# Keys and values of the second attention computed in the first experts' stage and kept in memory

## The chip, the cores and the metric

The kernel runs on one core of a Trainium2 chip. The metric is the time of one execution on the device in microseconds; lower is better. It stands as the median of three runs.

## The reference, cut to what matters

Sixteen batches of 256 tokens of width 256 pass through four layers, each added to its input `x`. The change touches the third layer and the place in the second where its keys and values are now made.

```python
x = x + attention_0(norm(x), ctx)
x = x + experts_0(norm(x))      # 8 experts, 2 for each token
K = ctx @ Wk.T + bk             # 16 batches of 120 context rows, 16 heads of 16
V = ctx @ Wv.T + bv
Q = norm(x) @ Wq.T + bq
x = x + softmax(mask(Q @ K.T / 4)) @ V @ Wo.T + bo
x = x + experts_1(norm(x))      # 32 experts, 4 for each token, and a shared one
```

K and V depend on the context alone. They need nothing that a layer before has computed.

## The kernel before

The program is four phases one after another, with a barrier of all engines between them: `phase_attend`, `phase_experts`, `phase_heads` and `phase_moe`. In each, every engine has its own written-out instruction stream, and semaphores order them. The order within a stream is given by the helper `unrolled` (L88): each part has a stage and a place, batch t does its stage k in step t + k, and within a step the engine takes its parts by rising place. An engine takes its stream strictly in order, so a part that waits holds back all behind it.

**Experts' phase.** It begins with routing. VectorE builds a one-hot table and counts with two matmuls of TensorE (L908, L909), then works through a long chain of small steps to each token's slot (L1057 to L1091), and builds one-hot tiles `in_lo` in four chunks (L1096). TensorE turns each chunk into the list of tokens of each expert (L915), GpSimd gathers their rows (L898), TensorE turns them over (L926), ScalarE and VectorE split them into a high and a low part (L999, L1131), and only then the first matmul of the first expert can run (L939). The split of the first expert's weights (L973 on ScalarE, L1106 on VectorE) is done during the routing. TensorE has next to nothing to do until then.

**Heads' phase (the second attention).** Per batch, by step and place:
- TensorE: `turn_x` (1.3), `queries` (3.3, 4.3), `keys` (4.5, L1352), `values` (5.4, L1358) and `scores(0)` (7.4, L1391 and L1397), all in stage 2; the other scores and the turning of the probabilities (`turn`, L1409) in stage 3; `attend` (L1424), `inverse_sums` (L1439) and `project` (6.3, 7.2, L1450) in stage 4; `turn_x3` (6.2, L1462) in stage 5; `gates` and `prefix` (5.6, L1479) of the next layer's router in stage 6.
- ScalarE: exponentials with their sums (L1533, four per part), the copy of the turned probabilities (`keep`, L1543), and the copies of queries, output and input.
- VectorE: the maxima (`peaks`, L1725), `spread_k` (6.2 and 6.3, L1715), which adds the bias to the keys and spreads them over two masked copies `kd`, `values` (6.4, L1706), both norms, the mixing of the first experts' rows, and the router's chain of about 25 small steps, with the copy of the prefix `pfx` (5.7, L1833) among them.
- SyncE loads the context of each batch, with a wait for the matmuls that read the buffer's last contents.

`turn_x3` waits for `pf_done` of the batch before, that is for VectorE's copy of the prefix at L1833, since both use the bank `ps_w`. `scores(0)` of the next batch stands behind it on TensorE, after `project(0)`, `turn(6)` and `project(1)`. `turn(n)` waits for ScalarE's exponentials n and for its copy `keep(n - 1)`, as there is one bank `ps_p`:

```python
pe.wait_ge(S["exp_done"], (t.n * NG + n + 1) * HPB)
wait(pe, S["pt_done"], t.n * NG + n)
...
wait(pe, S["pf_done"], t.n)      # turn_x3
```

## Time and profile before

| | us |
|---|---|
| median of three runs (1144.42 to 1148.35) | 1145.94 |
| the profiled execution's own time | 1152.54 |
| its span, first to last instruction | 1150.2 |
| experts' phase, first instruction to first of the next phase | 268 to 550 |
| heads' phase | 550 to about 966 |

The profiled execution is 6.6 us above the median, of which 2.3 us lie outside its span. The page of the profile gives the busy share of each engine over the whole span: TensorE 77%, VectorE 74%, ScalarE 51%, GpSimd 37%. These are means over four phases with different limits, so they say little of any one of them. The share of a phase is read from the view of busy time by stretches, and which engine waits for which from the view of waits and the order of time.

### The profile page before, as it was taken

The page shows a single profiled execution, that of the slowest core. Times are in us where ns is not written, and L with a number is a line of the kernel's source. Part 1 is how long each engine was busy: PE and PEld are TensorE (multiplying, and loading weights), DVE is VectorE, ACT ScalarE, POOL GpSimd, SP SyncE. Part 2 cuts the span into 40 slices and gives each one's busy share as a digit, 9 for nine tenths or more (in the row PEclk, how much of TensorE's full clock was granted, in tenths as well). Part 3 has the DMA queues.
Part 4 walks back from the last instruction along what each step waited for, and adds up shares of the span by engine and source line. Part 5 has one row for each costly group of instructions (what it writes and reads, how often), then busy time and mean ns, then how long its engine had stood idle before and what let it go on. Part 6 is the DMA issues. An engine that isn't in the chain of part 4 may idle for free. (4 is left out here: it accounts for less than half of the span.)

```text
span 1150.2 us, 22299 instructions
## 1 busy us (share of the span) xinstructions
...
## 2 busy tenths in 40 slices
...
GB/s 217 79 127 119 159 159 159 134 67 119 83 61 128 129 129 129 129 129 29 92 46 38 38 99 72 58 60 50 53 47 14 21 23 81 195 177 184 149 152 331
DMA packets 96771, 122.62 MB, mean 107 GB/s; under 512 B 15493, under 2 KB 83316, under 8 KB 94500
## 3 DMA queue, kind: packets, MB, share of 16 engines
...
## 5 line engine op out<-in xcount | busy, mean ns | idle before, releaser
L1533 ACT ACTIVATE h_pr<-h_ps_s,h_mx 128x120 f32<-128x120 f32 x512 | 178.9, 374 | 34.2 <-DVE h_mx L1725 33.1
L1325 POOL DMA_INDIRECT rows_d<-h_row,h_dest x128 | 128.7, 1006 | 137.1 <-DVE h_dest L1869 101.1
L1995 POOL DMA_INDIRECT sums_d<-m_yo,m_tok x64 | 102.5, 1601 | 43.0 <-ACT m_yo L2078 17.5
L1533 ACT ACTIVATION_READ_ACCUMULATOR h_pr<-h_ps_s,h_mx 128x1 f32 x512 | 112.6, 220 | 0.0
L898 POOL DMA_INDIRECT e_xg_all<-xn_d,e_tok_of x40 | 43.4, 1085 | 187.6 <-DVE e_yo L1161 144.7
L1725 DVE TENSOR_REDUCE h_mx<-h_ps_s 128x4 f32<-128x480 f32 x128 | 81.1, 646 | 38.2 <-PE h_ps_s L1397 37.9
L1008 ACT ACTIVATE e_hid_all<-e_ps_f,e_b 128x616 f32<-128x616 f32 x64 | 49.8, 778 | 90.0 <-PE e_ps_f L939 53.7
L1314 POOL DMA_INDIRECT h_yg<-y_d,h_slots x64 | 62.4, 975 | 84.2 <-DVE h_wts L1582 63.5
L954 PE MATMUL e_ps_y<-e_fc_hi,e_hid_hi 128*128 128x256 f32 (+1 forms) x320 | 92.3, 288 | 0.5 <-DVE e_fc_lo L1122 0.5
L1409 PE MATMUL h_ps_p<-consts,h_pr 128*120 128x128 f32 x512 | 81.0, 281 | 12.7 <-ACT h_pt L1543 11.9
L954 PE MATMUL e_ps_y<-e_fc_hi,e_hid_lo 128*128 128x256 f32 (+1 forms) x320 | 89.4, 279 | 0.0
L954 PE MATMUL e_ps_y<-e_fc_lo,e_hid_hi 128*128 128x256 f32 (+1 forms) x320 | 89.4, 279 | 0.0
L1543 ACT ACTIVATE h_pt<-h_ps_p 120x512 f32<-120x512 f32 x128 | 79.6, 622 | 4.6 <-PE h_ps_p L1409 3.0
L939 PE MATMUL e_ps_f<-e_xt_hi,e_fc_hi 128*128 128x308 f32 x256 | 78.4, 306 | 0.9 <-DVE e_xt_lo L1131 0.9
L939 PE MATMUL e_ps_f<-e_xt_lo,e_fc_hi 128*128 128x308 f32 x256 | 78.6, 307 | 0.0
L939 PE MATMUL e_ps_f<-e_xt_hi,e_fc_lo 128*128 128x308 f32 x256 | 78.5, 307 | 0.0
L1409 PEld LDWEIGHTS h_ps_p<-consts,h_pr 128*120 128x120 f32 x512 | 56.0, 139 | 34.3 <-ACT h_pr L1533 17.9
L382 POOL TENSOR_TENSOR a_wc_lo<-a_wc,a_wc_hi 128x512 fp32r<-128x512 f32 x16 | 20.6, 1285 | 149.3 <-ACT a_wc_hi L584 77.6
L1397 PE MATMUL h_ps_s<-h_kd,h_q_sb 32*128 32x240 f32 x512 | 70.0, 391 | 0.0
L954 PEld LDWEIGHTS e_ps_y<-e_fc_hi,e_hid_hi 128*128 128x128 f32 (+1 forms) x320 | 59.0, 184 | 1.1 <-DVE e_hid_lo L1141 0.5
L954 PEld LDWEIGHTS e_ps_y<-e_fc_hi,e_hid_lo 128*128 128x128 f32 (+1 forms) x320 | 59.2, 185 | 0.0
L954 PEld LDWEIGHTS e_ps_y<-e_fc_lo,e_hid_hi 128*128 128x128 f32 (+1 forms) x320 | 59.0, 184 | 0.0
...
## 6 DMA issues: line engine op xcount, KB each, us to landing
...
sums_d<-a_zeros SPq DMA_DIRECT2D x34, 256.0 KB, 3.3
...
m_part<-sums_d SPq DMA_DIRECT2D x32, 256.0 KB, 6.5
...
a_x_in<-in_x SPq DMA_DIRECT2D x16, 256.0 KB, 2.8
```

What stands on the lines that cost most here:

```text
L898: pool.indirect_dma_start(xg[t.p][:, c, :], None, xn1_d, bass.IndirectOffsetOnAxis(ap=tok_of[:, n:n + 1], axis=0)).then_inc(gathered[t.p], 16)
L939: mm = pe.matmul(ps_f[m % 2][:, n, 0:HALF0], l[:, k, m * P:(m + 1) * P], r[t.p][:, k, n * HALF0:(n + 1) * HALF0], start=i == 0, stop=i == ...
L954: mm = pe.matmul(ps_y[q][0:used(c), 0:D], l[:, m, c * P:c * P + used(c)], r[:, m, :], start=i == 0, stop=i == 3 * CH - 1)
L1008: act.activation(hid[m % 2][:, 0:USED0].rearrange("p (n s) -> p n s", n=2), ps_f[m % 2][:, :, 0:HALF0], ACT.Gelu, bias=b1[t.p][:, m:m + 1] ...
L1314: pool.indirect_dma_start(yg[t.p][:, c, :], None, y0_d, bass.IndirectOffsetOnAxis(ap=slots[t.p][:, c:c + 1], axis=0)).then_inc(yin[t.p], 16)
L1325: pool.indirect_dma_start(rows_d, bass.IndirectOffsetOnAxis(ap=dest[t.n % 3][:, n:n + 1], axis=0), row[t.n % 3][:, n // TOP1, :], None, bo ...
L1397: mm = pe.matmul(ps_s[m % 4][:, c * HPR * CTX:(c + 1) * HPR * CTX], q_sb[t.p][rows, c, s * P:(s + 1) * P], kd[t.p][rows, c].rearrange("p h ...
L1409: mm = pe.transpose(ps_p[0:CTX, h * P:(h + 1) * P], pr[n % 4][:, h, :], ident)
L1533: act.activation(pr[n % 4][:, h, :], ps_s[n % 4][:, h * CTX:(h + 1) * CTX], ACT.Exp, bias=mx[n % 4][:, h:h + 1], accum_out=sums[t.p][:, s, ...
L1543: act.activation(pt[t.p][:].rearrange("p (c r) i -> p c r i", c=DC)[:, :, g * HPR:(g + 1) * HPR, s * P:(s + 1) * P], ps_p[0:CTX, :].rearra ...
L1725: ve.tensor_reduce(mx[n % 4][:], ps_s[n % 4][:, 0:HPB * CTX].rearrange("p (h j) -> p h j", h=HPB), AX.X, ALU.max, negate=True).then_inc(S[ ...
L1995: pool.indirect_dma_start(sums_d[t.p], bass.IndirectOffsetOnAxis(ap=tok[t.q][:, c:c + 1], axis=0), yo[t.q][:, c, :], None, compute_op=ALU. ...
```

## The change

The keys and values of all 16 batches are computed at the start of the experts' phase. TensorE does seven batches of them while VectorE works on the slots, one between each two chunks of the token lists, and six behind the last chunk. ScalarE, instead of VectorE, moves them out of PSUM, in six pieces a batch (four for the two masked copies of the keys with the bias, two for the values), and SyncE writes them to two new tensors in memory, `kd_d` and `vm_d`, 240 KB a batch each. The values' bias comes in through one more matmul, whose operands GpSimd prepares at the start of the kernel. ScalarE's split of the first expert's weights now stands behind all 16 batches; the copy `total` on VectorE is gone, and `fc1_hi` has one buffer instead of two. In the heads' phase, `keys`, `values` and `spread_k` are gone, four small loads too; SyncE loads `kd` and `vm` of each batch instead of its context, and `scores(0)` and `attend(0)` wait for these loads.

```diff
+        kd_d = nc.dram_tensor("kd_d", (BATCH, P, DC, HPR, CTX), F32).ap()
+        vm_d = nc.dram_tensor("vm_d", (BATCH, CTX, HEADS, 2 * HD), F32).ap()
...
+                sp.dma_start(bv[0:1, :], a["bv"]).then_inc(s_bv, 16)
+                sp.dma_start(bv[BO_LO:BO_LO + 1, :], a["bv"]).then_inc(s_bv, 16)
...
+            pool.tensor_scalar(ones_two[:], zeros[0:BO_LO + 1, 0:P], 1.0, None, ALU.add).then_inc(s_two, 1)
+            pool.wait_ge(s_two, 1)
+            pool.tensor_copy(bv_both[:], zeros[0:BO_LO + 1, :]).then_inc(s_two, 1)
...
+            pool.tensor_tensor(bv_both[BO_LO:BO_LO + 1, :], bv[BO_LO:BO_LO + 1, :], bv_hi[BO_LO:BO_LO + 1, :], ALU.subtract).then_inc(s_two, 1)
+            pool.wait_ge(s_two, 6)
...
+    KV_FIRST = 7
...
-        total = sb("total", [P, NT * E0], F32)
         ran = sb("ran", [P, NT * E0], F32)
         ones_nt = sb("ones_nt", [P, NT], F32)
-        before = sb("before", [P, NT * E0], F32)
+        before = ran
...
+        y_all = sb("y_all", [P, 4, D], F32)
+        wk, wv = y_all[:, 0:DC], y_all[:, DC:2 * DC]
+        bk, kmask, bkm = sb("bk", [P, DC], F32), sb("kmask", [P, HPR], F32), sb("bkm", [P, DC, HPR], F32)
+        ct = [sb(f"ct{i}", [P, DC, CTX], F32) for i in range(3)]
+        kd, vm = two("kd", [P, DC, HPR, CTX], F32), two("vm", [CTX, HEADS, 2 * HD], F32)
...
-        fc1_hi, fc2_hi = two("fc1_hi", [P, DC, HID0], F32R), two("fc2_hi", [P, HC0, D], F32R)
+        fc1_hi, fc2_hi = sb("fc1_hi", [P, DC, HID0], F32R), two("fc2_hi", [P, HC0, D], F32R)
...
+        def kv_bank(b):
+            return ps_f[b // 2 % 2][:, b % 2, :]
...
+            def load_context(b):
+                wait(sp, ct_ld[b % 3], b // 3 * 16)
+                wait(sp, kv_ps, b - 2)
+                sp.dma_start(ct[b % 3][:], a["ctx_t"][b]).then_inc(ct_ld[b % 3], 16)
+            def store_kv(b):
+                sp.wait_ge(k_done, (b + 1) * DC * HPR)
+                sp.dma_start(kd_d[b], kd[b % 2][:]).then_inc(k_st[b % 2], 16)
+                sp.wait_ge(v_done, (b + 1) * 2)
+                sp.dma_start(vm_d[b], vm[b % 2][:]).then_inc(v_st[b % 2], 16)
+            for dst, src in ((bk[:], a["bk"]), (wk, a["wk_t"]), (wv, a["wv_t"])):
+                sp.dma_start(dst, src).then_inc(kv_par, 16)
+            for b in range(3):
+                load_context(b)
+            load_up(At(0, 0, 0))
+            load_down(At(0, 0, 0))
+            for b in range(BATCH):
+                if b + 3 < BATCH:
+                    load_context(b + 3)
+                store_kv(b)
+            def load_later_up(t):
+                if t.n > 0:
+                    load_up(t)
+            def load_later_down(t):
+                if t.n > 0:
+                    load_down(t)
+            unrolled(sp, [[(0, load_later_up), (5, load_later_down)], [(6 + c, store(c)) for c in range(ST)]], E0)
...
+            def keys_values(b):
+                if b == 0:
+                    pe.wait_ge(kv_par, 3 * 16)
+                pe.wait_ge(ct_ld[b % 3], (b // 3 + 1) * 16)
+                wait(pe, k_done, (b - 3) * DC * HPR)
+                wait(pe, v_done, (b - 3) * 2)
+                to = kv_bank(b)
+                for o in range(DC):
+                    for k in range(DC):
+                        pe.matmul(to[:, o * CTX:(o + 1) * CTX], wk[:, k, o * P:(o + 1) * P], ct[b % 3][:, k, :],
+                                  start=k == 0, stop=k == DC - 1)
+                pe.matmul(to[0:CTX, D:2 * D], ones_two[:, 0:CTX], bv_both[:], start=True, stop=False)
+                for k in range(DC):
+                    mm = pe.matmul(to[0:CTX, D:2 * D], ct[b % 3][:, k, :], wv[:, k, :], start=False, stop=k == DC - 1)
+                mm.then_inc(kv_ps, 1)
...
+            for b in range(KV_FIRST):
+                keys_values(b)
             for c in range(NT // CHUNK):
+                if c:
+                    keys_values(KV_FIRST + c - 1)
...
+            for b in range(KV_FIRST + NT // CHUNK - 1, BATCH):
+                keys_values(b)
...
-                    wait(act, f_ps, (t.n - 1) * CH)
-                    act.activation(fc1_hi[t.p][:, k, :], fc1[:, k, :], ACT.Copy).then_inc(w_hi, 1)
+                    wait(act, f_ps, t.n * CH)
+                    act.activation(fc1_hi[:, k, :], fc1[:, k, :], ACT.Copy).then_inc(w_hi, 1)
                 return part
+            def keys(b):
+                act.wait_ge(kv_ps, b + 1)
+                wait(act, k_st[b % 2], b // 2 * 16)
+                for o in range(DC):
+                    for h in range(HPR):
+                        act.activation(kd[b % 2][:, o, h, :], kv_bank(b)[:, o * CTX:(o + 1) * CTX], ACT.Identity,
+                                       bias=bkm[:, o, h:h + 1], scale=kmask[:, h:h + 1]).then_inc(k_done, 1)
+            def values(b):
+                wait(act, v_st[b % 2], b // 2 * 16)
+                for odd in range(2):
+                    act.activation(vm[b % 2][:, odd::2, odd * HD:(odd + 1) * HD],
+                                   kv_bank(b)[0:CTX, D:2 * D].rearrange("p (h x) -> p h x", x=HD)[:, odd::2, :],
+                                   ACT.Copy).then_inc(v_done, 1)
+            act.wait_ge(kv_prep, 3 + 2)
+            for b in range(KV_FIRST - 2):
+                keys(b)
+                values(b)
+            act.wait_ge(s_is, 1)
+            act.activation(in_hi[:, :, 1, :], is_hi, ACT.Copy, scale=consts[:, K_P:K_P + 1]).then_inc(s_row, 1)
+            for b in range(KV_FIRST - 2, BATCH):
+                keys(b)
+                values(b)
...
-            act.wait_ge(s_is, 1)
-            act.activation(in_hi[:, :, 1, :], is_hi, ACT.Copy, scale=consts[:, K_P:K_P + 1]).then_inc(s_row, 1)
...
+            for i in range(2):
+                ve.memset(vm[i][:], 0.0).then_inc(kv_prep, 1)
+            ve.wait_ge(kv_par, 3 * 16)
+            ve.wait_ge(kv_prep, 1)
+            for o in range(DC):
+                ve.tensor_scalar(bkm[:, o, :], kmask[:], bk[:, o:o + 1], None, ALU.mult).then_inc(kv_prep, 1)
             ve.wait_ge(s_pre, 1)
             ve.wait_ge(s_own, 2)
-            link(ve.tensor_copy(total[:], ps_y[1][:]))
+            total = ps_y[1]
...
-            for dst, src in ((wk[:], a["wk_t"]), (wv[:], a["wv_t"]), (wq[:], a["wq_t"]), (wo[:], a["wo_t"]),
-                             (bq[:], a["bq"]), (bk[:], a["bk"]), (bv[:], a["bv"].partition_broadcast(P)),
+            for dst, src in ((wq[:], a["wq_t"]), (wo[:], a["wo_t"]), (bq[:], a["bq"]),
                              (bo[0:1, :], a["bo"]), (bo[BO_LO:BO_LO + 1, :], a["bo"]), (gate_w16[:], a["gate_w"]),
                              (gate_b[:], a["gate_b"].partition_broadcast(P))):
                 sp.dma_start(dst, src).then_inc(S["par"], 16)
 
-            def load(t):
-                wait_apart(sp, loaded[t.p], t.h * 16, gate)
-                wait_apart(sp, S["k_ps"], t.n - 1, gate)
-                wait_apart(sp, S["v_ps"], t.n - 1, gate)
-                sp.dma_start(ct[t.p][:], a["ctx_t"][bass.ds(t.n, 1)].rearrange("a p k j -> (a p) k j")).then_inc(loaded[t.p], 16)
+            def load_keys(t):
+                wait(sp, k_in[t.p], t.h * 16)
+                wait(sp, S["s_ps"], (t.n - 1) * NG)
+                sp.dma_start(kd[t.p][:], kd_d[t.n]).then_inc(k_in[t.p], 16)
+            def load_values(t):
+                wait(sp, v_in[t.p], t.h * 16)
+                wait(sp, S["o_ps"], t.n - 1)
+                sp.dma_start(vm[t.p][:], vm_d[t.n]).then_inc(v_in[t.p], 16)
...
-                           [(0, load)],
-                           [],
+                           [(5.5, load_keys)],
+                           [(3, load_values)],
...
-            def keys(t):
-                pe.wait_ge(loaded[t.p], (t.h + 1) * 16)
-                wait(pe, S["ot_done"], t.n - 1)
-                wait(pe, S["kd_done"], t.n * DC)
-                wait(pe, S["v_done"], t.n * 2)
-                for o in range(DC):
-                    for k in range(DC):
-                        mm = pe.matmul(ps_kv[:, o * CTX:(o + 1) * CTX], wk[:, k, o * P:(o + 1) * P], ct[t.p][:, k, :],
-                                       start=k == 0, stop=k == DC - 1)
-                mm.then_inc(S["k_ps"], 1)
-            def values(t):
-                for k in range(DC):
-                    mm = pe.matmul(ps_kv[0:CTX, D:2 * D], ct[t.p][:, k, :], wv[:, k, :], start=k == 0, stop=k == DC - 1)
-                mm.then_inc(S["v_ps"], 1)
...
-                            pe.wait_ge(S["kd_done"], (t.n + 1) * DC)
+                            pe.wait_ge(k_in[t.p], (t.h + 1) * 16)
...
-                        pe.wait_ge(S["v_done"], (t.n + 1) * 2)
+                        pe.wait_ge(v_in[t.p], (t.h + 1) * 16)
...
-                later = min(t.n + 2, BATCH)
-                wait(pe, S["kd_done"], later * DC)
-                wait(pe, S["v_done"], later * 2)
+                wait(pe, S["ot_done"], t.n)
...
-                           [(1.3, turn_x), (3.3, queries(0)), (4.3, queries(1)), (4.5, keys), (5.4, values), (7.4, scores(0))],
+                           [(1.3, turn_x), (3.3, queries(0)), (4.3, queries(1)), (7.4, scores(0))],
...
-            def values(t):
-                ve.wait_ge(S["v_ps"], t.n + 1)
-                wait(ve, S["o_ps"], t.n - 1)
-                for odd in range(2):
-                    ve.tensor_tensor(vm[t.p][:, odd::2, odd * HD:(odd + 1) * HD],
-                                     ps_kv[0:CTX, D:2 * D].rearrange("p (h x) -> p h x", x=HD)[:, odd::2, :],
-                                     bv[0:CTX, :].rearrange("p (h x) -> p h x", x=HD)[:, odd::2, :], ALU.add
-                                     ).then_inc(S["v_done"], 1)
-            def spread_k(c):
-                def part(t):
-                    ve.wait_ge(S["v_ps"], t.n + 1)
-                    wait(ve, S["s_ps"], (t.n - 1) * NG)
-                    ve.scalar_tensor_tensor(kd[t.p][:, c], ps_kv[:, c * CTX:(c + 1) * CTX].unsqueeze(1).to_broadcast([P, HPR, CTX]),
-                                            bk[:, c:c + 1], kmask[:].unsqueeze(2).to_broadcast([P, HPR, CTX]),
-                                            ALU.add, ALU.mult).then_inc(S["kd_done"], 1)
-                return part
...
-                           [(6.2, spread_k(0)), (6.3, spread_k(1)), (6.4, values), (7.9, peaks(0))],
+                           [(7.9, peaks(0))],
```

## Rows read from the trace of the kernel before

**Rows 1.** Busy time by stretch: span in us, busy us (x instructions) of PE, PEld, DVE, ACT, POOL, granted clock, DMA share, GB/s
```profile
661.70:872.10 210.40, 202.16 (x1542) 141.69 (x1541) 189.62 (x700) 185.37 (x821) 116.50 (x116) 1.00 0.22 60
```

**Rows 2.** DVE in order of time: start us, us, engine, line, operation; spreading of keys
```profile
661.65 0.84 DVE L1715 SCALAR_TENSOR_TENSOR h_kd<-h_ps_kv,h_bk,h_kmask 128x240 f32<-128x240 f32 x2
...
872.05 0.84 DVE L1715 SCALAR_TENSOR_TENSOR h_kd<-h_ps_kv,h_bk,h_kmask 128x240 f32<-128x240 f32 x2
```

**Rows 3.** Waits from 640 to 850 us: engine and line, for whom: us, times, longest
```profile
ACT h_pr L1533 <- DVE h_mx L1725: 18.4, 10, 1.9
...
DVE h_mx L1725 <- PE h_ps_s L1397: 12.7, 19, 2.7
...
PE h_ps_w L1462 <- DVE h_pfx L1833: 6.1, 10, 0.7
```

**Rows 4.** One batch of the loop in order of time, 705 to 724 us
```profile
704.56 0.48 DVE L1706 TENSOR_TENSOR h_vm<-h_ps_kv,h_bv 120x128 f32<-120x128 f32 x2
...
705.66 0.57 PE L1391 MATMUL h_ps_s<-h_causal_bf,h_ident_bf 128*128 128x480 bf16 x2
...
715.09 1.08 PE L1397 MATMUL h_ps_s<-h_kd,h_q_sb 32*128 32x240 f32 x8
...
716.20 0.66 DVE L1725 TENSOR_REDUCE h_mx<-h_ps_s 128x4 f32<-128x480 f32 x1 [0.28 <-PE h_ps_s L1397]
...
718.61 1.12 PE L1352 MATMUL h_ps_kv<-h_ct,h_wk 128*128 128x120 f32 x8
...
721.16 1.03 PE L1358 MATMUL h_ps_kv<-h_wv,h_ct 128*120 128x256 f32 x4
721.46 0.61 ACT L1543 ACTIVATE h_pt<-h_ps_p 120x512 f32<-120x512 f32 x1
...
723.14 0.22 DVE L1833 COPY h_pfx<-h_ps_w 128x64 f32<-128x64 f32 x1
...
723.50 0.63 PE L1462 MATMUL h_ps_w<-consts,h_row 128*128 128x128 f32 x4 [0.67 <-DVE h_pfx L1833]
```

**Rows 5.** Busy time by stretch, columns as in rows 1: TensorE around changes of its clock
```profile
587.43:590.84 3.41, 1.31 (x11) 0.89 (x9) 1.41 (x4) 3.41 (x16) 2.50 (x4) 1.00 0.33 87
590.84:597.67 6.83, 6.83 (x24) 5.01 (x23) 2.03 (x6) 3.93 (x18) 0.49 (x1) 0.50 0.14 36
...
601.08:604.49 3.41, 1.76 (x13) 1.14 (x14) 2.36 (x9) 3.41 (x19) 0.00 (x0) 1.00 0.13 36
...
911.69:915.11 3.42, 3.42 (x10) 2.51 (x11) 1.13 (x5) 1.75 (x9) 0.98 (x1) 0.51 0.02 5
...
718.60:723.50 4.90, 4.24 (x34) 3.37 (x34) 4.70 (x20) 4.83 (x23) 2.39 (x3) 1.00 0.41 101
```

**Rows 6.** Routing of the experts' phase in order of time
```profile
272.72 2.00 ACT L973 ACTIVATE e_fc_hi<-e_fc 128x1024 fp32r<-128x1024 f32 x2 [2.30 <-DMA e_fc<-in_fc_t]
...
273.87 0.63 PE L909 MATMUL e_ps_y<-e_hot_bf,ones_bf 128*128 128x512 bf16 x1
...
300.51 0.20 DVE L1100 SCALAR_TENSOR_TENSOR e_tok_of<-e_tok 128x40 uint32<-128x40 f32 x1
300.63 2.35 DVE L1106 TENSOR_TENSOR e_fc_lo<-e_fc,e_fc_hi 128x1024 fp32r<-128x1024 f32 x2
...
310.88 0.85 DVE L1131 TENSOR_TENSOR e_xt_lo<-e_ps_x,e_xt_hi 128x256 fp32r<-128x256 f32 x2 [7.90 <-ACT e_xt_hi L999]
...
314.73 0.62 PE L939 MATMUL e_ps_f<-e_xt_hi,e_fc_hi 128*128 128x308 f32 x1 [0.94 <-DVE e_xt_lo L1131]
```

**Rows 7.** DMA issues of the whole run: output<-input, queue, count, size of one, median us to landing
```profile
x_res<-a_x SPq DMA_DIRECT2D x16, 256.0 KB, 2.4
```

**Rows 8.** Start of the heads' phase in order of time
```profile
554.70 0.43 SPq L1280 DMA_DIRECT2D h_gate_b<-in_gate_b  x1
...
557.91 0.22 DVE L1595 TENSOR_SCALAR h_ones_two<-h_zeros_two 33x128 fp32r<-33x128 f32 x1 [3.80 <-DMA h_gate_b<-in_gate_b]
...
579.47 0.84 ACT L1521 ACTIVATE h_q_sb<-h_ps_w,h_bqs 128x256 f32<-128x256 f32 x2 [3.87 <-PE h_ps_w L1374]
...
582.85 0.56 PE L1391 MATMUL h_ps_s<-h_causal_bf,h_ident_bf 128*128 128x480 bf16 x2 [1.03 <-DVE h_kd L1715]
```

More of the change, by code:

```diff
@@ L30 @@
 HPB = 4
+HPR = 32 // HD
 GROUPS = HEADS // HPB
@@ L765, in phase_experts @@
         "logits", "top2", "exp2", "w_own", "slot_own", "xn1_d", "y0_d"))
+    ones_two, bv_both, kd_d, vm_d = (env[k] for k in ("ones_two", "bv_both", "kd_d", "vm_d"))
     NT = TOP0 * TILES
     CHUNK = NT // 4
+    KV_FIRST = 7
     ctx = ExitStack()
@@ L825, in phase_experts @@
         hid_hi, hid_lo = sb("hid_hi", [P, HC0, SLOTS0], F32R), sb("hid_lo", [P, HC0, SLOTS0], F32R)
-        ys = two("ys", [P, D], F32)
-        yo = two("yo", [P, D], F32)
+        ys, yo = [y_all[:, i] for i in range(2)], [y_all[:, 2 + i] for i in range(2)]
         ps_x = [ctx.enter_context(nc.psum_tensor(f"e_ps_x{i}", [P, 512], F32)) for i in range(2)]
@@ L838, in phase_experts @@
              "y_ps ys_done yt_done yo_done w2_ld w2_hi w2_lo").split())
+        kv_par, kv_prep, kv_ps, k_done, v_done = (sem(n) for n in ("kv_par", "kv_prep", "kv_ps", "k_done", "v_done"))
+        ct_ld = [sem(f"ct_ld{i}") for i in range(3)]
+        k_st, v_st = [sem("k_st0"), sem("k_st1")], [sem("v_st0"), sem("v_st1")]
         gathered = [sem("gathered0"), sem("gathered1")]
@@ L937, in up @@
                         for k in range(DC):
-                            for l, r in ((fc1_hi[t.p], xt_hi), (fc1_hi[t.p], xt_lo), (fc1_lo, xt_hi)):
+                            for l, r in ((fc1_hi, xt_hi), (fc1_hi, xt_lo), (fc1_lo, xt_hi)):
                                 mm = pe.matmul(ps_f[m % 2][:, n, 0:HALF0], l[:, k, m * P:(m + 1) * P],
@@ L1173, in phase_heads @@
     w_own, slot_own, y0_d, rows_d, x3t_all = (env[k] for k in ("w_own", "slot_own", "y0_d", "rows_d", "x3t_all"))
+    ones_two, kd_d, vm_d = (env[k] for k in ("ones_two", "kd_d", "vm_d"))
     NC = HALVES * TOP0
```

62 lines of the change are left out of this document (34 added, 28 removed).

## The prediction

> **What bounds the kernel now.** I read the stages first, then the loop of the heads' phase, where work is taken away, then the routing, where it is put. In the loop TensorE is busy 202.2 of 210.4 us [rows 1], which looks like a bound: 96%. VectorE is busy 189.6 and ScalarE 185.4. Ten batches take 872.05 - 661.65 = 210.4 us [rows 2], so one takes 21.04.
>
> The busy share doesn't say what sets these 21.04 us; the waits do [rows 3]. Three of them come back in every batch: `turn_x3` on TensorE waits 0.6 us for VectorE's copy of the prefix, VectorE's maxima wait for scores (twice), and the first exponential waits 1.84 us for the first maximum. Followed round once, they close a ring [rows 4]. (a) TensorE works without a break worth naming from the start of `scores(0)` at 705.66 to the end of the scores that begin at 715.09, at 716.17: 10.5 us. (b) VectorE, which had waited 0.28 us for these, goes from 716.20 without a wait to the end of the prefix copy, 723.36: 7.2 us. (c) TensorE, idle 0.67 us, starts `turn_x3` at 723.50 and comes to the next `scores(0)` at 705.66 + 21.1 = 726.76: 3.3 us. Sum with the two hand-overs 21.1, the batch. So the ring sets the pace, and it has next to no slack.
>
> Now where the removed work lies. `keys` (718.61) and `values` (721.16) are on TensorE during (b), when it isn't in the ring. `spread_k` and `values` of VectorE (0.84 + 0.48 us, beginning at 703.80, one batch before the row at 724.90) stand behind the prefix copy, that is beside (c), where VectorE then waits about 1 us for the scores anyway (12.7 us in ten batches [rows 3], less the 0.28 at 716.20). **None of the removed work is in the ring.**
>
> **The change part by part.** *Loop, work removed.* TensorE loses 1.06 us (keys, until the next scores) and at most 1.03 (values) a batch [rows 4], VectorE 1.2. By the ring that is worth 0: what is late next is the prefix copy, as before. Bounds: 0, and 1.9 a batch if TensorE were the bound. I take 0.
>
> *Loop, clock.* What TensorE is left with during (b) is little. From 718.60 to 723.50 it is busy 4.24 of 4.90 us now [rows 5]. Without keys and values 2.2 us stay: the last scores (1.0), two turnings of probabilities (0.5 each) and the prefix (0.2). It can't spread out further, since the second turning waits for ScalarE's copy that ends at 721.94 [rows 4], and ScalarE has no gap there. TensorE would be idle from about 720.3 to 722.0 and from 722.5 to 723.5. The trace shows what such stretches do to the granted clock. After a stretch with 1.31 us busy of 3.41 (38%) it stood at 0.50, the 1.2 GHz level, for 6.83 us, with TensorE busy all the time; after one with 1.76 us busy (52%) it stayed at 2.4 GHz [rows 5]. The stretch after the change has 2.2 of 4.9, 45%, and half of that time goes to scores that use 32 rows of the array, with idle time in the rest. I take it that the clock falls in most batches, about when (c) begins. Another low stretch, at 911.69, lasted 3.4 us [rows 5], so a fall costs half of 3.4 to 6.8 us on the path, 1.7 to 3.4, as (c) and (a) are dense TensorE work. Some of the low time can lie before 723.5 and cost nothing. I take 2.4 a batch, for the 12 batches (of 16) whose step has the prefix copy in it: +29 us, bounds 0 (it never falls) and 3.4 x 15 = 51. This term decides the sign.
>
> The Trainium skill ("TensorE: Matmul & The Clock Gate", section "A second HAM failure mode: psum-queue depth-cycling") says that short idle times between groups of matmuls can be frequent enough to make the clock swing. By that rule the term is well above 0, and the trace agrees with its low stretch at 590.84.
>
> *Loop, loads.* The load of `kd` is issued one step, about a batch, before its scores; SyncE's queue holds it behind the store of the router's input, which ends its wait at the end of a step. 256 KB land in 2.4 us [rows 7], so with 19 us to go nothing waits: 0, upper bound 2 us at the start.
>
> *Routing.* TensorE's work a batch at 2.4 GHz: keys 1.06, values 0.9 to 1.03 [rows 4], the bias matmul, which the trace doesn't show, 0.1 to 0.5 (0.56 us is the pair at 705.66): 2.15. From the end of the counting matmuls at 274.5 [rows 6], 16 batches take 34.4 us, the first three microseconds at 1.2 GHz cost 1.5 and the four chunks about 2.6, which ends at 313.0. Ten batches and the chunks are done at about 300.5 to 301, where the last chunk is done now (300.51), so the list is not late: it is hidden behind VectorE's chain, and stays so while the first batches keep their pace. Six batches, 12.9 us, come after it; they cover the gathers. ScalarE, 1.6 us behind, has its last pieces out at 314.6 and only then splits the first expert's weights, 2.00 us to 316.6; VectorE's part (2.35 us, half of it overlapped) ends at 318.0. Then the five turnings, 314.73 - 310.88 = 3.85 us [rows 6], and the first expert's matmul starts at 321.8 instead of 314.7: **+7.1 us**, the rest of the phase the same. Lower bound +5: the split overlaps better. Upper: two buffers and a store of 240 KB between uses. A piece is 128x120 and takes about 0.25 us (two of 128x256 take 0.84 [rows 8]), so keys take 1.0, then the store 2.4 [rows 7], 3.4 for two batches, below 4.3; if the store takes twice as long under this load it is 5.8, 0.75 a batch more, +12: +19 in all.
>
> *Start of the heads' phase.* Four loads fewer ahead of the last parameter (554.70, waited for until 557.91 [rows 8]), 0.47 us of queue each: -1.9. The first scores start at 582.85, after the wait for `kd`, though the queries are done at 580.31: -2.5. Together -4.4, bounds -2.5 (TensorE's clock may be low there for longer) and -6.
>
> *Hidden.* GpSimd's six small operations at the start of the kernel and SyncE's two extra loads (some 3.5 and 0.9 us) lie before GpSimd's first operand is needed; VectorE's memsets fall in its wait for the counting matmuls; the single `fc1_hi` waits for matmuls that VectorE's half of the split already waits for. 0 each, 1 at most if the cover is short.
>
> **Sum.** -4.4 + 7.1 + 29 - 1 (keys on the path in the second step) = +30.7 on the profiled execution's 1152.5 (span 1150.2), so 1183. That execution is 6.6 us over the median; for the median of 1145.9 it makes 1176.6, say 1176.
>
> **The rivals.**
> 1. *The clock holds, the ring stays.* For it: TensorE's stretch of 1.76 us of 3.41 kept it, and 45% is between that and 38%. Against: the idle time is in two blocks right before (c). It gives -4.4 + 7.1 = +2.7: 1149, from 1142 (+5, -6, -3 of gaps closed) to 1163 (with the slow stores, +19).
> 2. *TensorE is the bound, and the work taken off it is time won: faster.* Place: (b). For it: 96% busy, more than any other engine [rows 1]. Against: it waits 0.67 us for the prefix in every batch, so it has slack exactly there. It decides if the start of (c) follows from TensorE's order and not from VectorE. Price: -1.9 x 12 = -23, with the rest -20: 1126.
> 3. *The routing is paced by its stores, and the clock falls less:* +19 and some 1.2 a batch, 1175; within the forecast's range, no case of its own.
>
> The skill ("Perfetto Trace Analysis", section "Identifying the Most-Contended Engine") warns that matmul busy time is no good measure of TensorE's headroom and takes weight loads' share instead. Here that is 141.7 of 210.4 us, 67% [rows 1], below both other engines, so by it rival 2 falls away and rival 1 keeps its 1149.
>
> **How the numbers follow.** A difference under 0.3%, 3.4 us, is about what a measurement of this kernel can't tell from none. Forecast, falling clock: 0.55, range 1157 to 1195 (1.2 to 3.4 a batch, with +5 to +14 of routing). Rival 1: 0.25, of which 0.13 within 0.3%, 0.10 slower, 0.02 faster. Rival 2: 0.18. The rest, 0.02, slower. So faster 0.20, same 0.13, slower 0.67. The range for 8 in 10 takes the forecast's and rival 1's, 1143 to 1195; it leaves out rival 2.
>
> **What would show each step right or wrong.** In the profile after: the granted clock of the heads' loop below 1.00, with low stretches about each `turn_x3` and the projections at twice their time, and a batch of about 23.5 us; rival 1 shows a clock of 1.00 and 21.1, rival 2 about 19.2. `turn_x3` still waits for the prefix copy, now 1 us or more. L939 starts near 322; the token list is done at 301 give or take 1. The first `scores(0)` comes about 28 us after the first parameter load of the phase, 4.4 less than now. I'm wrong if the loop's clock stays at 1.00, or if the batch gets shorter than 20.5 us.

## The result, and the profile after

The median goes from 1147.14 to 1195.93 us (four runs each): **4.3% slower, ratio 1.043 [1.036, 1.050]**. The profiled execution after took 1197.37 us with a span of 1195.5, so its span is 45.3 over the 1150.2 of before. The prediction was 1176, from 1143 to 1195: right in the sign, short by 20 us, and 0.9 us outside its range.

The loop of the heads' phase first, as in [rows 1, 2]. VectorE adds the projection to the residual once a batch; nine batches lie between these two rows of the kernel after:

```profile
704.28 0.68 DVE L1827 TENSOR_TENSOR x_res<-h_ps_o,x_res 128x512 f32<-128x512 f32 x1
...
918.99 0.68 DVE L1827 TENSOR_TENSOR x_res<-h_ps_o,x_res 128x512 f32<-128x512 f32 x1
```

That is 214.71 / 9 = 23.86 us a batch, against 21.04. The windows view after, with the columns of [rows 1]: the nine batches, the 4.90 us that end where `turn_x3` starts, the low stretch about it in this batch and in the next, and what lies between the two:

```profile
704.28:918.99 214.71, 192.89 (x1280) 129.77 (x1278) 160.05 (x592) 166.30 (x739) 104.51 (x105) 0.86 0.23 63
738.05:742.95 4.90, 2.73 (x23) 1.75 (x22) 4.69 (x22) 4.80 (x23) 0.00 (x0) 0.92 0.10 26
742.40:749.20 6.80, 6.38 (x19) 4.51 (x19) 3.29 (x16) 4.10 (x18) 2.82 (x3) 0.51 0.02 4
766.30:773.10 6.80, 6.35 (x19) 4.51 (x19) 3.26 (x16) 4.07 (x17) 2.84 (x3) 0.51 0.03 6
749.20:766.30 17.10, 15.12 (x126) 9.91 (x123) 14.49 (x51) 14.43 (x66) 9.22 (x10) 0.99 0.32 91
```

Each of these batches has one stretch of 6.8 us at 1.2 GHz (clock 0.51 over the two windows shown) and is at 2.4 GHz for the rest. The stretch starts at 742.2 in the first of them, 0.7 us ahead of `turn_x3`. TensorE's own work fell by two matmul groups, yet its busy time is 192.89 / 9 = 21.4 us a batch, over the 20.2 of before: less work lasts longer. One batch after in order of time shows what the low stretch covers:

```profile
741.80 0.72 PE L1513 MATMUL h_ps_p<-consts,h_pr 128*120 128x128 f32 x4 [1.76 <-ACT h_pt L1645]
...
742.58 0.22 DVE L1912 COPY h_pfx<-h_ps_w 128x64 f32<-128x64 f32 x1
...
742.95 1.08 PE L1564 MATMUL h_ps_w<-consts,h_row 128*128 128x128 f32 x4 [0.42 <-DVE h_pfx L1912]
...
744.68 2.07 PE L1552 MATMUL h_ps_o<-h_wo,h_o_t 128*128 128x256 f32 x4
...
747.40 1.83 PE L1552 MATMUL h_ps_o<-h_wo,h_o_t 128*128 128x256 f32 x4
...
749.07 0.57 PE L1495 MATMUL h_ps_s<-h_causal_bf,h_ident_bf 128*128 128x480 bf16 x2
...
750.68 1.22 DVE L1804 TENSOR_REDUCE h_mx<-h_ps_s 128x4 f32<-128x480 f32 x2 [4.75 <-PE h_ps_s L1501]
...
751.37 0.36 ACT L1635 ACTIVATE h_pr<-h_ps_s,h_mx 128x120 f32<-128x120 f32 x1 [2.64 <-DVE h_mx L1804]
```

Of before, `turn_x3` is in [rows 4]; its first projection and its next `scores(0)` are:

```profile
724.49 1.13 PE L1450 MATMUL h_ps_o<-h_wo,h_o_t 128*128 128x256 f32 x4
...
726.76 0.57 PE L1391 MATMUL h_ps_s<-h_causal_bf,h_ident_bf 128*128 128x480 bf16 x2
```

From `turn_x3` to the next `scores(0)` it is 749.07 - 742.95 = 6.1 us, where it was 726.76 - 723.50 = 3.3. The whole extra 2.8 us lies there, in part (c) of the ring: a projection group takes 2.07 us instead of 1.13. VectorE and ScalarE get it as waits, as the waits of ten batches after show against [rows 3] (12.7 and 18.4 us there):

```profile
DVE h_mx L1804 <- PE h_ps_s L1501: 49.3, 18, 4.8
ACT h_pr L1635 <- DVE h_mx L1804: 26.3, 10, 2.7
```

The routing, to set beside [rows 6]. ScalarE (L1072, L1078) brings keys and values out of PSUM, L1063 and L1227 split the first expert's weights, L1016 turns its rows, L1029 is its first matmul:

```profile
271.48 0.63 PE L991 MATMUL e_ps_y<-e_hot_bf,ones_bf 128*128 128x512 bf16 x1 [8.79 <-DVE e_hot_bf L1168]
...
299.71 0.20 DVE L1221 SCALAR_TENSOR_TENSOR e_tok_of<-e_tok 128x40 uint32<-128x40 f32 x1
...
307.87 1.48 ACT L1072 ACTIVATE e_kd<-e_ps_f,e_bkm,e_kmask 128x120 f32<-128x120 f32 x4 [2.05 <-DMA kd_d<-e_kd]
...
309.60 1.15 PE L982 MATMUL e_ps_f<-e_ct,e_y_all 128*128 128x120 f32 x8 [1.15 <-DMA e_ct<-in_ctx_t]
...
317.78 0.46 ACT L1078 ACTIVATE e_vm<-e_ps_f 120x128 f32<-120x128 f32 x2
318.10 2.03 ACT L1063 ACTIVATE e_fc_hi<-e_fc 128x1024 fp32r<-128x1024 f32 x2
...
319.21 2.36 DVE L1227 TENSOR_TENSOR e_fc_lo<-e_fc,e_fc_hi 128x1024 fp32r<-128x1024 f32 x2 [19.30 <-ACT e_fc_hi L1063]
...
322.06 1.09 PE L1016 MATMUL e_ps_x<-consts,e_xg_all 128*128 128x128 f32 x4 [7.14 <-DVE e_xt_lo L1252]
...
325.33 0.62 PE L1029 MATMUL e_ps_f<-e_xt_hi,e_fc_hi 128*128 128x308 f32 x1 [0.93 <-DVE e_xt_lo L1252]
```

From the second counting matmul to the first expert's matmul it is 325.33 - 271.48 = 53.85 us, where it was 314.73 - 273.87 = 40.86: +13.0. This stretch is not the same in every execution. Eight of the kernels here have the same experts' phase (after, fill_both, no_loads, route_only, fill_late, fill_keys, x3_bank and x3_fill), and in their profiles the first expert's matmul comes 53.6 to 57.1 us after VectorE's cast of the one-hot rows, which starts the counting; in the one profile of before it comes 41.7 us after it. So against the profile of before the same code gives +12 to +15, and +13.0 is the value of this pair.

The start of the heads' phase, beside [rows 8]:

```profile
563.51 0.43 SPq L1397 DMA_DIRECT2D h_gate_b<-in_gate_b  x1
...
566.84 0.49 DVE L1697 CAST h_bo_both<-h_zeros_two 33x256 fp32r<-33x256 f32 x2 [3.09 <-DMA h_gate_b<-in_gate_b]
...
588.18 0.84 ACT L1623 ACTIVATE h_q_sb<-h_ps_w,h_bqs 128x256 f32<-128x256 f32 x2 [3.87 <-PE h_ps_w L1478]
...
589.08 0.58 PE L1495 MATMUL h_ps_s<-h_causal_bf,h_ident_bf 128*128 128x480 bf16 x2 [0.93 <-ACT h_q_sb L1623]
```

The phase's first load is issued at 561.16 after and at 550.45 before, so its first scores come 27.9 us after it instead of 32.4: -4.5.

The sum: first phase -2.4 (the experts' phase begins at 265.6 instead of 268.0), routing +13.0, start of the heads' phase -4.5, first scores to first residual add +3.8 (46.9 against 43.1), first to last add +35.4 (341.1 against 305.7), the rest the same. That makes +45.3, the difference of the spans.

### The profile page after: what moved, and what is told of

It is laid out like the page before. It is cut to its first block and busy times, and to the rows that moved or that the text cites. A ratio compares the mean times of both kernels' runs of the same rounds, so it can differ in the third digit from the quotient of the medians.

```text
span 1195.5 us, 22423 instructions
## 1 busy us (share of the span) xinstructions
PE 931.2 (78%) x6273; PEld 761.9 (64%) x6274; DVE 830.3 (69%) x2667; ACT 609.8 (51%) x2024; POOL 422.4 (35%) x377
## 5 line engine op out<-in xcount | busy, mean ns | idle before, releaser
L1513 PE MATMUL h_ps_p<-consts,h_pr 128*120 128x128 f32 x512 | 90.2, 304 | 36.6 <-ACT h_pt L1645 35.9
L963 POOL DMA_INDIRECT e_xg_all<-xn_d,e_tok_of x40 | 42.7, 1067 | 200.1 <-DVE e_y_all L1282 155.6
L1513 PEld LDWEIGHTS h_ps_p<-consts,h_pr 128*120 128x120 f32 x512 | 63.1, 151 | 61.8 <-ACT h_pr L1635 38.9
L1029 PE MATMUL e_ps_f<-e_xt_hi,e_fc_hi 128*128 128x308 f32 x256 | 78.5, 307 | 0.9 <-DVE e_xt_lo L1252 0.9
L1029 PE MATMUL e_ps_f<-e_xt_lo,e_fc_hi 128*128 128x308 f32 x256 | 78.8, 308 | 0.0
L1029 PE MATMUL e_ps_f<-e_xt_hi,e_fc_lo 128*128 128x308 f32 x256 | 78.7, 307 | 0.0
L1552 PE MATMUL h_ps_o<-h_wo,h_o_t 128*128 128x256 f32 x128 | 60.7, 629 | 0.0
L1501 PEld LDWEIGHTS h_ps_s<-h_kd,h_q_sb 32*128 32x128 f32 x512 | 44.7, 188 | 23.7 <-issue 17.1
```

Source lines behind the costliest of these rows:

```text
L1029: mm = pe.matmul(ps_f[m % 2][:, n, 0:HALF0], l[:, k, m * P:(m + 1) * P], r[t.p][:, k, n * HALF0:(n + 1) * HALF0], start=i == 0, stop=i == ...
L1501: mm = pe.matmul(ps_s[m % 4][:, c * HPR * CTX:(c + 1) * HPR * CTX], q_sb[t.p][rows, c, s * P:(s + 1) * P], kd[t.p][rows, c].rearrange("p h ...
L1513: mm = pe.transpose(ps_p[0:CTX, h * P:(h + 1) * P], pr[n % 4][:, h, :], ident)
L1552: mm = pe.matmul(ps_o[:, s * D:(s + 1) * D], o_t[t.p][:, c, s * P:(s + 1) * P], wo[:, c, :], start=False, stop=c == DC - 1, skip_group_che ...
```

## The experiments

Theory 1: TensorE's idle time beside VectorE's work makes its clock fall in each batch, and the ring pays for it. Theory 2: the loads of kd and vm are a new wait. For the routing: ScalarE's queue, or the stores behind it.

**fill_both.** Dummy matmuls in the places of the removed ones:

```
+            def fill_keys(t):
+                wait(pe, S["ot_done"], t.n - 1)
+                for o in range(DC):
+                    for k in range(DC):
+                        pe.matmul(ps_kv[:, o * CTX:(o + 1) * CTX], wq[:, k, o * P:(o + 1) * P], wq[:, k, 0:CTX],
+                                  start=k == 0, stop=k == DC - 1)
+            def fill_values(t):
+                for k in range(DC):
+                    pe.matmul(ps_kv[0:CTX, D:2 * D], wq[:, k, 0:CTX], wo[:, k, :], start=k == 0, stop=k == DC - 1)
...
-  [(1.3, turn_x), (3.3, queries(0)), (4.3, queries(1)), (7.4, scores(0))],
+  [(1.3, turn_x), (3.3, queries(0)), (4.3, queries(1)), (4.5, fill_keys), (5.4, fill_values), (7.4, scores(0))],
```

> The kernel after, with dummy matmuls (constant weights, results unused) of the same shapes and at the same two places in TensorE's order where the kernel before had keys and values; nothing else differs from the kernel after, the loads of kd and vm stay. Theory 1 (the batch is longer because TensorE's idle time beside VectorE's stretch from the maxima to the prefix copy makes the granted clock fall): the clock of the loop goes back to 1.00, the batch from 23.87 to 21.0 us, and the whole by some 35 us to 1158-1162. Theory 2 (the loads of kd and vm, or another order on the queues, are the new wait): the batch stays at 23.9 and the whole at 1196 or above.

Measured: 1157.8 us, ratio to the kernel before 1.0056 [1.0025, 1.0087]. The windows view of ten batches, and of the 4.90 us ahead of one `turn_x3`:

```profile
699.52:908.33 208.81, 201.87 (x1542) 141.67 (x1540) 175.71 (x643) 184.20 (x819) 111.42 (x113) 1.00 0.25 70
...
772.50:777.40 4.90, 4.39 (x34) 3.41 (x34) 4.70 (x22) 4.83 (x23) 1.84 (x2) 1.00 0.42 73
```

Clock 1.00, 20.8 to 21.1 us a batch, 305.3 us from first to last add. **More work for TensorE, whose results nobody uses, makes the kernel 38 us faster than the kernel after.** The loads are still there, so theory 2 falls. And since 305.3 is also what the kernel before took (305.7), what was taken off VectorE and the queues was worth 0.4 us in 15 batches. TensorE's removed work is put back here, so this run doesn't price it.

**no_loads.** The first two batches' loads alone:

```
 def load_keys(t), load_values(t):
+    if t.n > 1:
+        return
-    pe.wait_ge(k_in[t.p], (t.h + 1) * 16)
+    pe.wait_ge(k_in[t.p], 16)
-    pe.wait_ge(v_in[t.p], (t.h + 1) * 16)
+    pe.wait_ge(v_in[t.p], 16)
```

> The kernel after, but kd and vm are loaded for the first two batches only and used for all (so the attention of the other batches sees the context of the first two). Theory 1 (clock): nothing changes, 23.9 us a batch and 1193-1199. Theory 2 (loads wait, or their traffic slows others): the batch goes down towards 21.0 and the whole towards 1160.

Measured: 1196.5 us, 1.038 [1.031, 1.046], 23.9 us a batch, the same spacings as the kernel after to 0.1 us. The loads cost nothing.

**route_only.** The kernel after with `phase_heads` of the kernel before, whole; no other line differs.

> The experts' phase of the kernel after (keys and values computed and stored) with the heads' phase of the kernel before, which computes its own again and does not read the stored ones. If the parts of the change add up: the kernel before plus 13 us of routing less the 2.4 us by which the first phase was shorter, 1156-1161, with 21.0 us a batch and a clock of 1.00 in the loop. If the longer loop came from the experts' phase in some way (its stores still under way, or the clock), it would show here as well, with more than 1170.

Measured: 1159.4 us, 1.0085 [1.0053, 1.0117]; 21.0 to 21.1 us a batch, clock 1.00. The parts add up, and the loop's loss comes with the changed heads' phase, not from the experts' phase ahead of it.

**fill_late.** The same two functions, elsewhere in TensorE's order (`turn_x3` is at 6.2):

```
-  (4.5, fill_keys), (5.4, fill_values), (7.4, scores(0))],
+  (7.3, fill_keys), (7.35, fill_values), (7.4, scores(0))],
```

> The kernel after with the same dummy matmuls (keys and values, 2.1 us a batch) moved behind turn_x3, right ahead of the first scores, where TensorE has no idle time. It tells the place of the work from its amount. Theory (the idle time beside VectorE's stretch makes the clock fall): that idle time is as in the kernel after, so the clock still falls in every batch, and the dummy work comes on top on the path: 25-28 us a batch, 1210-1250. Rival (the clock goes by how much TensorE does in a batch, wherever it is): the clock holds, and the batch is 21.0 plus the 2.1 at most: 21-23.1, 1158-1190.

Measured: 1213.6 us, 1.0523 [1.049, 1.0557]; 24.3 to 25.9 us a batch. TensorE in order of time in one batch of it:

```profile
749.31 0.62 PE L1513 MATMUL h_ps_p<-consts,h_pr 128*120 128x128 f32 x4 [1.72 <-ACT h_pt L1656]
750.46 0.63 PE L1564 MATMUL h_ps_w<-consts,h_row 128*128 128x128 f32 x4 [0.53 <-DVE h_pfx L1923]
751.01 0.79 PE L1549 MATMUL h_ps_o<-h_bo_both,ones_two 33*128 33x512 f32 x1
751.73 2.07 PE L1552 MATMUL h_ps_o<-h_wo,h_o_t 128*128 128x256 f32 x4
```

The windows view ahead of and behind that `turn_x3`:

```profile
745.56:750.46 4.90, 2.66 (x23) 1.75 (x22) 4.70 (x22) 4.84 (x23) 0.00 (x0) 1.00 0.00 1
750.46:757.00 6.54, 6.54 (x22) 5.11 (x22) 2.77 (x12) 3.54 (x15) 3.04 (x3) 0.54 0.02 5
```

The same two idle times (1.72 and 0.53 us) as in the kernel after (1.76 and 0.42), and the clock falls here too, as in all 13 batches of the loop ahead of the last two spacings. TensorE does as many matmuls in a batch as in fill_both; only their place differs, and it is worth 56 us. A part of these is the filler's own time, which is on the path in this place: 2.1 us a batch at 2.4 GHz. With the clock held that would make at most 23.1 us a batch, so what a batch of 24.3 us and more takes above that comes of the clock. What counts is where the idle time is, not how much TensorE does in a batch.

**fill_keys.** The keys' place alone:

```
-  (4.5, fill_keys), (5.4, fill_values), (7.4, scores(0))],
+  (4.5, fill_keys), (7.4, scores(0))],
```

> The kernel after with the dummy matmuls in the place of keys alone (1.06 us a batch), none in the place of values. If half of the removed work is enough to hold the clock: 21.0 us a batch and 1157-1162. If the clock still falls, in all or some batches: 22-23.9 us and 1170-1198. I think that the values' place, the later one, is the one that counts, since TensorE's idle time right ahead of turn_x3 stays: 1185.

Measured: 1165.1 us, 1.0135 [1.0091, 1.0179]; my 1185 was too high. Most batches take 20.8 to 21.1, two 24.2 and two 22.6. Those in which the clock held are as short as in fill_both, without the matmuls in the values' place: that half of TensorE's removed work was worth nothing. Windows ahead of and behind `turn_x3` in a batch in which the clock held, and in the next one, in which it fell:

```profile
661.27:666.17 4.90, 3.61 (x30) 2.75 (x30) 4.70 (x22) 4.87 (x23) 0.00 (x0) 1.00 0.02 3
682.24:687.14 4.90, 3.56 (x30) 2.75 (x30) 4.70 (x22) 4.82 (x23) 1.84 (x2) 1.00 0.31 82
666.17:669.40 3.23, 3.23 (x17) 2.50 (x18) 2.78 (x12) 3.10 (x15) 0.37 (x1) 1.00 0.01 3
687.14:693.10 5.96, 5.96 (x18) 4.17 (x19) 2.78 (x12) 3.55 (x15) 2.52 (x3) 0.52 0.09 35
```

The same 30 matmuls went ahead of both. Over all 13 batches TensorE was busy 3.49 to 3.61 of the 4.90 us ahead of `turn_x3` in those that held the clock (but for the first, 4.00, and the last, 4.24) and 3.55 to 3.61 in the four that lost it. So here the work of a batch doesn't decide alone whether the clock falls; what else does is left open.

**x3_bank.** Does the ring hold `turn_x3`? Its output goes to the bank that keys and values left free:

```
 def turn_x3(t):
-    wait(pe, S["q_done"], min(t.n + 4, BATCH) * DC)
-    wait(pe, S["pf_done"], t.n)
+    wait(pe, S["ot_done"], min(t.n + 2, BATCH))
-    mm = pe.transpose(ps_w[:, k * SEQ + s * P:k * SEQ + (s + 1) * P], row[t.n % 3][:, s, k * P:(k + 1) * P], ident)
+    mm = pe.transpose(ps_kv[:, k * SEQ + s * P:k * SEQ + (s + 1) * P], row[t.n % 3][:, s, k * P:(k + 1) * P], ident)
 def gates(t):
+    wait(pe, S["pf_done"], t.n)
 def inverse_sums(t):
+    wait(pe, S["x3t_sb"], t.n - 1)
 def turned_x3(t):
-    act.activation(x3_t[t.p][:], ps_w[:] ...
+    act.activation(x3_t[t.p][:], ps_kv[:] ...
```

> The kernel after with turn_x3 written to the PSUM bank that the change left free of keys and values, so that it waits for the attended values of the next batch instead of the prefix copy; the wait for that copy moves to the gates' matmuls. Theory 1a (the ring of scores, VectorE's stretch and turn_x3 sets the batch): the ring opens, turn_x3 fills TensorE's idle time, and the batch falls to about 19-20 us, next bound by the engines' own work (TensorE 18.1 us at full clock, ScalarE 18.5, VectorE 17.8): 1130-1150. If the ring opens and the clock still falls in each batch: about 21-22 and 1155-1170. If the wait for the prefix copy is not what holds turn_x3: 23.9 and 1196.

Measured: 1190.6 us, 1.0355 [1.030, 1.041]: none of the three. Most batches take 23.4 us, one 20.2, some 21.8. TensorE in one batch, in order of time:

```profile
676.40 1.05 PE L1513 MATMUL h_ps_p<-consts,h_pr 128*120 128x128 f32 x4 [1.70 <-ACT h_pt L1646]
677.24 1.06 PE L1564 MATMUL h_ps_kv<-consts,h_row 128*128 128x128 f32 x4
```

The wait for the prefix copy is gone, but `turn_x3` stands in TensorE's queue behind a turning of probabilities that waits 1.70 us for ScalarE's copy. That idle time stays, and the clock falls with it.

**x3_fill.** The edits of x3_bank and of fill_both, and since both now use `ps_kv`:

```
 def fill_keys(t):
     wait(pe, S["ot_done"], t.n - 1)
+    wait(pe, S["x3t_sb"], t.n - 3)
```

> The two edits together: turn_x3 in the freed PSUM bank and the dummy matmuls in the places of keys and values. In the run with the bank alone most batches took 23.4 us with a low stretch of the clock, and the one batch in which the clock held took 20.2. Theory 1 (clock on top of an opened ring): the clock holds in every batch, which then takes 20.0-20.5 us instead of the 20.95 of the dummy matmuls alone: 1144-1152. Rival (the 20.2 was a batch that only gave back what its neighbours lost, and the ring stays closed elsewhere): 20.9-21.1 and 1157-1160, as with the dummy matmuls alone.

Measured: 1145.6 us, 0.9963 [0.9929, 0.9997]; 20.1 to 20.3 us a batch, clock 1.00. So the ring was real, and a batch is 0.7 to 0.8 us shorter when it is opened; with the falling clock most of that was hidden.

**few_stores.** Stores of two batches, which the heads' phase then loads; ScalarE waits for these two alone, and otherwise for its own pieces of the batch before:

```
 def store_kv(b):
+    if b > 1:
+        return
...
-    wait(act, k_st[b % 2], b // 2 * 16)
+    wait(act, k_st[b % 2], min(b // 2, 1) * 16)
+    wait(act, k_done, (b - 1) * DC * HPR)
...
-    sp.dma_start(kd[t.p][:], kd_d[t.n]).then_inc(k_in[t.p], 16)
+    sp.dma_start(kd[t.p][:], kd_d[t.p]).then_inc(k_in[t.p], 16)
-    sp.dma_start(vm[t.p][:], vm_d[t.n]).then_inc(v_in[t.p], 16)
+    sp.dma_start(vm[t.p][:], vm_d[t.p]).then_inc(v_in[t.p], 16)
```

> The kernel after, but kd and vm are stored for the first two batches only, and the heads' phase loads those two over and over (so the attention of the other batches sees the wrong context; no load is left out). If the routing is paced by the stores with two buffers: ScalarE's ten us of waits for kd_d<-e_kd go, TensorE is the pace (2.24 us a batch), ScalarE's last pieces are out at about 315 instead of 317.9, and the first expert's matmul starts at 322-323 instead of 325.3: 2-3 us less, 1192-1194. If the waits are cover for TensorE's own pace: 325 and no difference. The loop stays at 23.9 us a batch with both.

Measured: 1195.1 us, 1.0371 [1.0301, 1.044]. The last pieces of keys begin 42.7 us after VectorE's cast of the one-hot rows, which starts the counting, instead of 45.8, and the first expert's matmul comes 51.6 us after it instead of 54.7: 3.1 us less. With all stores this stage took 53.6 to 57.1 us in eight profiles, so it is shown that the stores cost time; how much, from 2.0 to 5.5 us, is not. In the kernel after a store of 240 KB took 3.5 us (kd) and 4.0 us (vm) from issue to landing in the median, here 2.0 and 2.9. ScalarE is paced by TensorE then (ScalarE in order of time):

```profile
309.67 1.48 ACT L1075 ACTIVATE e_kd<-e_ps_f,e_bkm,e_kmask 128x120 f32<-128x120 f32 x4 [0.43 <-PE e_ps_f L988]
311.02 0.45 ACT L1082 ACTIVATE e_vm<-e_ps_f 120x128 f32<-120x128 f32 x2
311.91 1.48 ACT L1075 ACTIVATE e_kd<-e_ps_f,e_bkm,e_kmask 128x120 f32<-128x120 f32 x4 [0.43 <-PE e_ps_f L988]
```

**route_fast** (three edits of the routing's end):

```
+ON_DVE = (11, 13, 15)
 def keys_values(b):
-    wait(pe, k_done, (b - 3) * DC * HPR)
-    wait(pe, v_done, (b - 3) * 2)
+    out_of_bank(pe, b - 4, "k")
+    out_of_bank(pe, b - 4, "v")
...
 for b in range(KV_FIRST - 2, BATCH):
+    if b == 12:
+        for k in range(DC):
+            split_up(k)(At(0, 0, 0))
+    if b not in ON_DVE:
         keys(b)
         values(b)
-for k in range(DC):
-    split_up(k)(At(0, 0, 0))
... (VectorE)
+spread(11)
 for k in range(DC):
     split_up(k)(At(0, 0, 0))
+spread(13)
+spread(15)
```

`out_of_bank` waits for the engine that has the batch, in SyncE's stores too; `spread(b)` on VectorE is the `spread_k` and `values` of the kernel before, without the bias of the values.

> The kernel after with three changes of the routing's end: VectorE, idle from 299.9 to 319.2, brings the keys and values of batches 11, 13 and 15 out of PSUM; ScalarE splits the first expert's weights before batch 12; TensorE waits for the batch four back instead of three. If ScalarE's queue (pieces, then the split, then the turned rows) is what the first expert waits for, its first matmul starts at 319-320 instead of 325.3 and the whole is 5-6 us shorter, 1189-1192. If it is the stores or the context's loads, 323-325 and 1193-1196.

Measured: 1196.7 us, 1.0405 [1.0335, 1.0474]. The first expert's matmul comes 51.4 us after the cast instead of 54.7, so 3.3 and not 5 to 6; the three kernels below with the same edits have 50.8 to 52.0. ScalarE in order of time:

```profile
304.55 2.03 ACT L1077 ACTIVATE e_fc_hi<-e_fc 128x1024 fp32r<-128x1024 f32 x2
...
313.74 1.48 ACT L1086 ACTIVATE e_kd<-e_ps_f,e_bkm,e_kmask 128x120 f32<-128x120 f32 x4 [3.73 <-DMA kd_d<-e_kd]
```

And TensorE:

```profile
312.88 1.15 PE L996 MATMUL e_ps_f<-e_ct,e_y_all 128*128 128x120 f32 x8 [1.11 <-DMA e_ct<-in_ctx_t]
...
320.97 0.62 PE L1043 MATMUL e_ps_f<-e_xt_hi,e_fc_hi 128*128 128x308 f32 x1 [0.93 <-DVE e_xt_lo L1282]
```

With ScalarE's own work out of the way, the stores (3.73 us) and the late context loads behind them in SyncE's queue are next. In few_stores and in this run the 3 us are not in the median of the total: the first spacings of the loop are 22.7, 24.2, 24.1, 24.0 instead of 21.1, 23.5, 23.7, 23.8, low stretches again.

**x3_fill_route, x3_keys_route, x3_values_route.** The edits of x3_fill and of route_fast together; of the dummy groups the first has both, the second and the third one each (the values' group of the third with the two waits of `fill_keys`):

```
-  (4.5, fill_keys), (5.4, fill_values), (7.4, scores(0))],
+  (4.5, fill_keys), (7.4, scores(0))],
...
-  (4.5, fill_keys), (5.4, fill_values), (7.4, scores(0))],
+  (5.4, fill_values), (7.4, scores(0))],
```

> Turn_x3 in the freed bank, both dummy matmuls, and the three changes of the routing's end. The parts should add: 1145.6 less the 3 us by which the routing's end came earlier with the change alone, if the clock's low stretches at the start of the heads' phase do not take it back (in the run with the routing's change alone they did): 1141-1146, 20.2 us a batch. If they take it back here too: 1145-1149.

> As the run before it, but with the dummy matmuls in the keys' place only. With both of them TensorE is busy 99% of the loop, so they are now on the path. If the clock holds with half of them: 19.1-19.5 us a batch and 1128-1137. If it falls in part of the batches, as it did in 4 of 13 with half the filler and the closed ring: some of them take 22, 1140-1155.

> The same with the dummy matmuls in the values' place only, later in TensorE's order, right ahead of turn_x3. Same two outcomes: 19.1-19.5 us a batch and 1128-1137 if the clock holds, 1140-1155 if it falls in a part of the batches. If the clock goes by where the idle time lies, this place should hold it better than the keys' place.

Measured: 1146.4 us, 0.9931 [0.9892, 0.9969]; 1144.0, 0.9922 [0.9891, 0.9954]; 1141.5, **0.9903 [0.9878, 0.9928]**. The last beats the kernel before by 1.0% and is 4.5% below the median of the kernel after; the three intervals overlap, so their order is not shown. All three take 20.2 us a batch: half the filler holds the clock here, in either place, but 19.1 to 19.5 didn't come. My reading that TensorE, at 99% busy in x3_fill, had become the bound fell. The windows view of ten batches of x3_values_route:

```profile
652.97:855.20 202.23, 189.96 (x1460) 132.04 (x1461) 179.30 (x660) 183.97 (x822) 114.90 (x115) 1.00 0.29 82
```

Its waits in the same stretch:

```profile
ACT h_pr L1680 <- DVE h_mx L1849: 12.9, 11, 1.4
DVE h_mx L1849 <- PE h_ps_s L1531: 12.5, 19, 1.1
PE h_ps_p L1543 <- ACT h_pt L1690: 12.3, 20, 1.1
```

TensorE is now idle 12 us of 202, with the same batch. These waits go round TensorE, VectorE and ScalarE once a batch; that they are the next ring is argued from them, no run tests it. The spacings of the residual adds in seven of the kernels, in us:

```
kernel            first four            5th to 12th   last two     first to last add
before            19.5 20.9 21.1 21.1   20.9-21.1     19.2 15.6    305.7
after             21.1 23.5 23.7 23.8   23.8-23.9     19.2 15.6    341.1
fill_both         19.5 20.9 20.9 21.0   20.8-21.1     19.8 15.3    305.3
fill_late         24.3 24.3 25.9 25.1   24.3-25.9     19.8 15.3    359.8
x3_bank           21.2 23.5 23.5 20.2   21.8-23.5     20.4 14.4    328.9
x3_fill           19.5 20.2 20.2 20.2   20.1-20.3     18.6 14.0    294.7
x3_values_route   19.5 20.2 20.2 20.2   20.1-20.3     20.0 14.4    296.2
```

## Why the prediction was wrong in size

*Removed work is not in the ring, 0.* Right for VectorE's part: 305.3 against 305.7 us with TensorE's places filled (fill_both). Right for TensorE's values as well: the batches of fill_keys in which the clock held lack them and take the same 20.8 to 21.1 us. For its keys only a run of the opened ring can say: x3_values_route lacks them and takes 20.2 us a batch, as x3_fill does with them.

*The clock falls when (c) begins, in the batches whose step has the prefix copy.* Right: 12 batches with 6.8 us at 1.2 GHz, from 0.7 us ahead of `turn_x3` on in the batch shown; the batch before the 12 lost the clock too, for 3.4 us. Rival 1 falls (the clock didn't hold), and rival 2 too: with the clock held and half of the work off, a batch was not shorter than before. *Its price, 2.4 a batch and +29, bounds 0 and 51*: mis-sized, and the first half of the miss. I took half of a low stretch of unknown length, 3.4 to 6.8 us; it was the long one, 6.8 us, in all 12 of them, and 2.82 us a batch came of it on the path: 12 x 2.82 = 33.8. The step before had 1.6 more, together the 35.4. A further 3.8 lies ahead of the first add, where I had counted nothing. It is not shown to be the removed work's: fill_both took 47.6 us from first scores to first add, route_only, with the heads' phase of before, 45.4, against 46.9 after and 43.1 before. There the low stretches shift from kernel to kernel.

*What TensorE does ahead of (c)*: 2.2 of 4.9 us forecast, 2.73 measured, with the same groups in it: the two turnings took 1.38 us together and not 1.0, and 0.13 of the queries fell in it. The wait for the prefix copy, forecast at 1 us or more, was 0.42. Most of the idle time stood before the second turning instead, 1.76 us for ScalarE's copy. Of the 4.90 us, 2.73 and 2.66 busy went ahead of a fall, 3.61, 4.24 [rows 5] and 4.39 of none, 3.56 of one. The rule that I took from the Trainium skill ("TensorE: Matmul & The Clock Gate", section "A second HAM failure mode: psum-queue depth-cycling"), that short idle times between groups of matmuls can make the clock swing, agrees with all of these runs.

*Loads, 0.* Right (no_loads).

*Routing, +7.1.* Mis-sized: +13.0. The term that failed is when ScalarE's last pieces are out. In the time of the kernel before I had 314.6; it was 318.1 and 2.4 more for the earlier start, 320.5, so 5.9 late. The stores have the largest part of it, 3.1 us in the one pair of profiles (few_stores). The forecast had taken 2.4 us for a store and nothing on the path; one took 3.5 to 4.0 us in the median, and ScalarE waited up to 2.05 us for it. Of the remaining 2.8, 1.4 is TensorE's pace, 2.24 us a batch and not 2.15. The last 1.4 was not taken apart; it is less than the 3.5 us by which this stretch differs between profiles of the same code. From the pieces to the first expert's matmul it took 7.2 us, as forecast. The list of tokens came 1.6 us later after the counting than before (28.2 against 26.6), and nothing on the path waited for it.

*Start of the heads' phase, -4.4.* Right: -4.5, with 1.8 from the parameter loads (5.7 us after the first of them instead of 7.5) and the wait for `kd` gone.

*Keys on the path in the second step, -1.* Not seen. *The first phase* was 2.4 us shorter, which no step foresaw. It varies as much between executions: the cast that starts the counting stands at 266.3 to 270.7 us in the profiles of all kernels with the change, and at 273.0 in the one of before.

Forecast +30.7 and measured +45.3 on the profiled span. The difference of 14.6 is +5.9 routing, +6.4 clock in the loop (35.4 against 29), +3.8 ahead of the first add, +1 for the second step, -2.4 first phase, -0.1 start of the heads' phase. The lower end of the stated range is loose too: its own terms (1.2 x 12, +5, -4.4 and -1 on 1145.9) make 1160 and not 1157.
